# Turning two key blocks of the attention probabilities together, with four buffers and a lag of 12 slots

### Which function is being tuned?

```python
# mod = silu(c) @ wmod, cut into sa, ca, ga, sb, cb, gb
h = layernorm(x) * (1 + ca) + sa
q, k, v = rope(h @ wq), rope(h @ wk), h @ wv          # per head
s = (q / sqrt(DH)) @ (k / sqrt(DH)).T - 1e30 * causal_mask
o = softmax(s) @ v
x = x + ga * (o @ wo)
h = layernorm(x) * (1 + cb) + sb
x = x + gb * (relu(h @ W1 + b1) @ W2 + b2)
```

### Which lines change?

The blocks c+2 and c+3 are turned together in every second slot, ahead of the other work of that slot, where block c+1 was turned in every slot. `LAG` goes from 10 to 12 and the slots of the score rows, splits and output parts move by two as well. The turned blocks have four buffers in SBUF (the PSUM banks stay two). The first 512 columns of row block 6 are normalised by VectorE, as those of row block 7 were, and no longer by GpSimd. The output part of one slot goes behind that slot's value product.

```diff
-SCORE_SLOT = [-1, 0, 1, 3, 4, 6, 7, 9]
-LAG = 10
+SCORE_SLOT = [1, 2, 3, 5, 6, 8, 9, 11]
+LAG, TURNED = 12, 4
-Q_SPLIT, K_SPLIT, V_SPLIT, V_LOW = 0, 5, 3, 5
+Q_SPLIT, K_SPLIT, V_SPLIT, V_LOW = 2, 7, 5, 7
-FIRST_PARTS = {5: [0, 1], 8: [2, 3]}
-SECOND_PARTS = {11: [0, 1], 0: [2, 3]}
+FIRST_PARTS = {7: [0, 1], 10: [2, 3]}
+SECOND_PARTS = {1: [0, 1], 2: [2, 3]}
...
-        pT_hi = placed("pT_hi", PLACE["pT"], [P, 2, CW], F32R)
-        pT_lo = placed("pT_lo", PLACE["pT"] + 4, [P, 2, CW], F32R)
+        pT_hi = placed("pT_hi", PLACE["pT"], [P, TURNED, CW], F32R)
+        pT_lo = placed("pT_lo", PLACE["pT_lo"], [P, TURNED, CW], F32R)
...
                 if j == 0 and group == 1:
-                    pe.wait_ge(norm_done, NT * g + 7)
-                    pe.wait_ge(last_norm_done, g + 1)
+                    pe.wait_ge(norm_done, NT * g + 6)
+                    pe.wait_ge(last_norm_done, 2 * (g + 1))
...
-            for slot in range(8, LAST_SLOT + 1):
+            for slot in range(10, LAST_SLOT + 1):
                 c = slot - LAG
-                if 0 <= c + 1 < SLOTS * HEADS:
-                    turn_probs(c + 1)
-                if slot % SLOTS == 0:
+                if c % 2 == 0 and 0 <= c + 2 < SLOTS * HEADS:
+                    turn_probs(c + 2)
+                    turn_probs(c + 3)
+                if slot % SLOTS == 2:
                     parts(slot)
                 row(slot)
-                if slot % SLOTS > 0:
+                if slot % SLOTS > 2:
                     parts(slot)
                 if c >= 0:
                     attend(c)
+                if slot % SLOTS == 1:
+                    parts(slot)
...
-                if c >= 2:
-                    act.wait_ge(pv_done, c - 1)
+                if c >= TURNED:
+                    act.wait_ge(pv_done, c - TURNED + 1)
...
-                if 0 <= c + 1 < SLOTS * HEADS:
-                    turned_high(c + 1)
+                if 0 <= c + 2 < SLOTS * HEADS:
+                    turned_high(c + 2)
...
-                if i == NT - 1:
-                    dve.wait_ge(inv_done, NT * (g + 1))
+                if i >= NT - 2:
+                    dve.wait_ge(inv_done, NT * g + i + 1)
                     p = probs[:, p_column(i):p_column(i) + CW]
...
-                p = probs[:, p_column(i) + (CW if i == NT - 1 else 0):p_column(i + 1)]
+                p = probs[:, p_column(i) + (CW if i >= NT - 2 else 0):p_column(i + 1)]
```

More of the change, by code:

```diff
@@ L91, in scores_at @@
     return None
-FIRST_PARTS = {5: [0, 1], 8: [2, 3]}
-SECOND_PARTS = {11: [0, 1], 0: [2, 3]}
-LAST_AT = [3, 5, 7, 9]
+FIRST_PARTS = {7: [0, 1], 10: [2, 3]}
+SECOND_PARTS = {1: [0, 1], 2: [2, 3]}
+LAST_AT = [5, 7, 9, 11]
 def outputs_at(slot):
@@ L104, in outputs_at @@
         found += [(2 * (g - H), h, 1) for h in FIRST_PARTS[at]]
-    began = g if at >= 10 else g - 1
-    if H <= began < HEADS and at in SECOND_PARTS:
-        found += [(2 * (began - H) + 1, h, 0) for h in SECOND_PARTS[at]]
+    if H < g <= HEADS and at in SECOND_PARTS:
+        found += [(2 * (g - 1 - H) + 1, h, 0) for h in SECOND_PARTS[at]]
     if g == HEADS and at in LAST_AT:
@@ L790, in attend @@
                 three(pe, o_ps[1 - group][:, c0:], v[g % 2][:, j, 0, :], v[g % 2][:, j, 1, :],
-                      pT_hi[:, c % 2, c0:], pT_lo[:, c % 2, c0:], j == 0, j == 4 * group + 3).then_inc(pv_done, 1)
+                      pT_hi[:, c % TURNED, c0:], pT_lo[:, c % TURNED, c0:], j == 0, j == 4 * group + 3).then_inc(pv_done, 1)
             def output(u, h, bank_, groups, units):
@@ L858, in parts @@
                     g = slot // SLOTS
-                    output(u, h, bank_, 2 * (g - 1) + 1 if bank_ == 1 else 2 * g, u if u > 8 * (B - 1) else u - 1)
+                    output(u, h, bank_, 2 * (g - 1) + 1 if bank_ == 1 else 2 * (g - 1), u if u > 8 * (B - 1) else u - 1)
             modulation(0)
@@ L866, in _ @@
                     if n == CHUNKS - 1:
-                        row(s - 4)
+                        row(s - 2)
                     if n in (2, 5) and s == 1:
@@ L1002, in turned_high @@
                 act.wait_ge(pT_done, c + 1)
-                if c >= 2:
-                    act.wait_ge(pv_done, c - 1)
-                act.activation(pT_hi[:, c % 2, c0:], pT_ps[c % 2][:, c0:], ACT.Copy).then_inc(pT_hi_done, 1)
+                if c >= TURNED:
+                    act.wait_ge(pv_done, c - TURNED + 1)
+                act.activation(pT_hi[:, c % TURNED, c0:], pT_ps[c % 2][:, c0:], ACT.Copy).then_inc(pT_hi_done, 1)
             def attended_high(c):
@@ L1069, in normalised2 @@
                 if index == 0:
-                    act.wait_ge(pv_done, SLOTS * (HEADS - 1))
+                    act.wait_ge(pv_done, SLOTS * HEADS)
                     act.wait_ge(k_lo_made, HEADS)
@@ L1136, in _ @@
                     if n == CHUNKS - 1:
-                        slot_work(s - 4)
+                        slot_work(s - 2)
                 if n in (1, 4):
                     modulation(1 if n == 1 else 2)
-            for slot in range(8, LAST_SLOT + 1):
+            for slot in range(10, LAST_SLOT + 1):
                 slot_work(slot)
@@ L1326, in turned_low @@
                 dve.wait_ge(pT_hi_done, c + 1)
-                dve.tensor_tensor(pT_lo[:, c % 2, c0:], pT_ps[c % 2][:, c0:], pT_hi[:, c % 2, c0:].bitcast(F32),
+                if c == 0:
+                    dve.wait_ge(q_lo_made, 2)
+                    dve.wait_ge(k_lo_made, 2)
+                dve.tensor_tensor(pT_lo[:, c % TURNED, c0:], pT_ps[c % 2][:, c0:], pT_hi[:, c % TURNED, c0:].bitcast(F32),
                                   ALU.subtract).then_inc(pT_lo_done, 1)
@@ L1349, in slot_work @@
                 c = slot - LAG
-                if 0 <= c + 1 < SLOTS * HEADS:
-                    turned_low(c + 1)
+                if 0 <= c + 2 < SLOTS * HEADS:
+                    turned_low(c + 2)
                 unit = finished_at(slot)
```

### Where does the old version spend its time?

How to read it: one execution, slowest core, us unless ns; L and a number is a source line. 1 busy time by engine, 2 the same in 40 slices (tenths; PEclk the granted TensorE clock), 3 DMA queues, 4 the chain that set the end, 5 groups by cost and what they waited for, 6 DMA issues and landing times.

```text
span 2732.2 us, 34495 instructions
## 1 busy us (share of the span) xinstructions
PE 2630.3 (96%) x12424; PEld 2171.1 (79%) x12424; DVE 1647.3 (60%) x2810; ACT 1247.4 (46%) x2251; POOL 1272.8 (47%) x802
## 2 busy tenths in 40 slices
PE   3999999998999999999889999999999899999999
PEld 1787888877888888888777888888887688888887
DVE  4454455437777777777665544454534866677776
ACT  2333333337666666666433333333333544444443
POOL 2333334459777777777455544454544220011110
PEclk7999999999999999999999999999999999999999
DMA  5977888843333333333256546554565687777775
GB/s 179 224 182 154 176 185 186 171 131 93 113 110 114 112 112 113 108 110 115 90 196 220 185 170 226 198 192 166 209 246 206 210 280 250 240 245 248 256 254 173
DMA packets 260970, 488.08 MB, mean 179 GB/s; under 512 B 45744, under 2 KB 82864, under 8 KB 260800
## 3 DMA queue, kind: packets, MB, share of 16 engines
q1 hardware_dynamic: 260800, 485.89, 58.2%
HBM read 284.35 MB, written 201.46 MB: 178 GB/s over the span
## 4 chain that ended last, share of the span: by engine, by line
PE 83%; DVE 7%; POOL 3%; DMA 2%; ACT 2%; issue 1%; SPq 1%; DVEq 0%; ACTq 0%; POOLq 0%
PE banks L335 27%; PE banks L337 26%; PE banks L336 26%; PE banks L774 3%; DVE banks L1310 2%; DVE pT_lo L1327 1%; DMA ln_stats<-mean_rstd 1%; POOL probs L1597 1%; ACT pT_hi L1005 1%; DVE oT_lo L1337 1%; PE banks L697 1%; POOL w_s L1655 0%; POOL w L1655 0%; DMA qk_rows<-qk_stage 0%; DVE x_group L1410 0%
## 5 line engine op out<-in xcount | busy, mean ns | idle before, releaser
L1597 POOL TENSOR_SCALAR probs<-probs,inv_sum 128x512 f32<-128x512 f32 (+6 forms) x256 | 436.9, 1713 | 164.4 <-DVE inv_sum L1317 161.9
L1113 ACT ACTIVATE operand_hi<-operand 128x512 fp32r<-128x512 f32 x448 | 281.0, 632 | 323.5 <-PE banks L337 279.3
L1446 DVE TENSOR_TENSOR operand_lo<-operand,operand_hi 128x512 fp32r<-128x512 f32 x448 | 328.6, 754 | 162.2 <-ACT operand_hi L1113 159.2
L335 PE MATMUL banks<-h2T_hi,w_hi 128*128 128x512 f32 x1024 | 399.0, 390 | 2.1 <-DVE h2T_lo L1418 1.8
L337 PE MATMUL banks<-h2T_hi,w_lo 128*128 128x512 f32 x1024 | 399.1, 390 | 0.0
L336 PE MATMUL banks<-h2T_lo,w_hi 128*128 128x512 f32 x1024 | 399.1, 390 | 0.0
L335 PE MATMUL banks<-operand_hi,w_combo_hi 128*128 128x512 f32 x896 | 351.2, 392 | 14.7 <-DVE operand_lo L1446 14.4
L336 PE MATMUL banks<-operand_lo,w_combo_hi 128*128 128x512 f32 x896 | 349.6, 390 | 0.0
L337 PE MATMUL banks<-operand_hi,w_combo_lo 128*128 128x512 f32 x896 | 349.6, 390 | 0.0
L1090 ACT ACTIVATE a_stage<-banks,b_columns 128x512 f32<-128x512 f32 x256 | 173.1, 683 | 261.2 <-PE banks L337 246.7
L1327 DVE TENSOR_TENSOR pT_lo<-banks,pT_hi 128x512 fp32r<-128x512 f32 (+3 forms) x384 | 212.7, 554 | 114.1 <-ACT pT_hi L1005 114.0
(11 more groups left out here) (143 smaller groups left out, 5598.4 us busy)
## 6 DMA issues: line engine op xcount, KB each, us to landing
operand<-a_operands SPq DMA_DIRECT2D x224, 512.0 KB, 4.9
a_operands<-a_stage SPq DMA_DIRECT2D x64, 1024.0 KB, 4.7
a_operands<-a_stage SPq DMA_DIRECT2D x64, 768.0 KB, 3.5
qk_rows<-qk_stage SPq DMA_DIRECT2D x128, 256.0 KB, 4.1
xn<-in_x SPq DMA_DIRECT2D x16, 1024.0 KB, 6.1
xt<-in_xT SPq DMA_DIRECT2D x16, 1024.0 KB, 8.1
v_rows<-v_stage SPq DMA_DIRECT2D x64, 256.0 KB, 4.1
x_res<-in_xT SPq DMA_DIRECT2D x64, 256.0 KB, 2.6
```

The costliest lines, as they stand in the source:

```text
L335: pe.matmul(out, a_hi, b_hi, start=start, stop=False)
L1113: act.activation(op_hi[step % RINGS][:], operand[:, r % 4, step % 2, :], ACT.Copy).then_inc(op_hi_done, 1)
L1446: dve.tensor_tensor(op_lo[step % RINGS][:], operand[:, step // 2 % 4, step % 2, :], op_hi[step % RINGS][:].bitcast(F32), ALU.subtract).the ...
L1597: pool.tensor_scalar(p, p, inv_sum[:, g % 2, i:i + 1], None, ALU.mult).then_inc(norm_done, 1)
```

### How fast was the old version?

| | before |
|---|---|
| median of 3 runs | 2737.14 us (2732.99 to 2740.53) |
| profiled execution | 2733.99 us, span 2732.2 us |
| TensorE (PE) busy | 2630.3 us, 96% of the span |
| VectorE (DVE) busy | 1647.3 us, 60% |
| ScalarE (ACT) busy | 1247.4 us, 46% |
| GpSimd (POOL) busy | 1272.8 us, 47% |
| 760 to 840 us: PE, DVE, ACT, POOL busy | 78.94, 58.10, 52.02, 61.44 of 80 us |
| 1240 to 1320 us: PE, DVE, ACT, POOL busy | 78.23, 59.72, 51.20, 58.84 of 80 us |

### Faster or slower?

Change in run time: -0.3%.

The kernel takes 2727.35 us (2725.24 to 2729.03, 6 runs), against 2737.02 us before on the same chip: a ratio of 0.997 with a 95% interval of 0.996 to 0.998, 9.7 us faster.

The account below looks back on a forecast made before the run. The prediction took TensorE to set the attention stage's time, with only waits to win. About 21 us gone less 10 us given back made some 11 us faster, 2726 us, between 2714 and 2738 in 8 cases of 10.

Parts of the forecast that it names:

- The waits that go: TensorE's waits before a value product and behind a score row, both to vanish: 0.3 to 0.75 us per head.
- The upper end: 0.75 us per head: about 0.5 us before the value product plus 0.25 us at the output product.
- the lower end: 0.3 us per head: 0.22 us shown idle before the value product, some 0.1 us at the output product.
- the two waits: Value product after four transposes (0.22 to about 0.5 us) and output product behind a score row (0.1 to 0.25 us).
- What is given back: New TensorE waits at the last score row and at a pair's PSUM bank, 10 us in all.
- the second block of a pair waiting for its PSUM bank: Bank freed late by ScalarE and VectorE: 0 to 0.4 us per head, say 0.15, or 5 us.
- the sum: The forecast's total: about 21 us gone, 10 us given back, some 11 us faster.
- The last row: Its normalised half just fits where outputs lie between; the first four heads wait about 1.3 us each, 5 us.
- The 2 us for eight transposes in a row: Turning blocks in pairs, eight transposes in a row instead of twice four, saves perhaps 2 us.
- the two terms of 5 us each: Given back: 5 us in the first four heads at the last score row, 5 us at the pair's PSUM bank.
- 10 to 24: Microseconds gained over 32 heads from the vanished waits of 0.3 to 0.75 us per head.

### Why was the prediction right, and which of its terms were off?

**The main cause.** In the steady heads (26 that have output products) TensorE waited for VectorE at two places: about 0.5 us before the value product of block 4 (0.85 us from the start of four transposes to it, where four transposes elsewhere take 0.35), and 0.25 us before an output product that stood behind a score row (0.37 us between two starts whose pace is 0.12). Turning every block at least two slots ahead, together with the output part behind the value product, takes both away. With these two things, their four buffers and lag, and GpSimd's work as before, a head falls from 23.44 to 22.65 us with pairs and to 22.66 us with single blocks, so 0.79 us; the change as made reaches 23.05 us, because it also gave VectorE half of row block 6, which costs 0.40 us per head. 0.39 us over 26 heads is 10.2 us; the medians differ by 9.7.

**The waits that go.** The prediction put them at 0.3 to 0.75 us per head; 0.79 us was there to be had. The upper end, worked out from the starts, was nearly right, and the lower end, from the idle time shown, too low: the profile showed 0.22 us idle where the starts leave 0.5, since the modelled ends of the transposes cover the rest.

**The output part needs the earlier turning.** The prediction added up the two waits as if each went by itself. The kernel before with the output part moved alone took 2752.1 us, 13 us more than its own before: block 1 was then waited for instead (0.83 us between starts). The change with the output part put back took 2745.8 us, 7 us more than its own before; but there VectorE also had half of row block 6 ahead of the low half that the output part waits for (0.59 us between starts), so whether the earlier turning gains anything alone is not shown.

**What is given back in the steady heads was mis-sized and misplaced.** The prediction charged 0.15 us per head for the second block of a pair waiting for its PSUM bank, beside the query and value splits. In the steady heads the bank was the place, but at block 3 near the end of the head, with 0.38 us in one head (0.66 us from start to start against 0.28 when it does not wait), and the cause was the half row that the change hands to VectorE: an instruction of 0.97 us, for which the sum had no term at all. It took twice the 0.49 us that the same instruction takes for row block 7; by an estimate from the rows, at 0.49 us the low half that frees the bank would have been done near 1037.5, just ahead of the transposes at 1037.61, so by this estimate the loss hangs on the slowing. No run varied that by itself. With that half back on GpSimd the kernel took 2720.7 us, 0.9935 of before, against 0.997 for the change. When single blocks avoided the bank, the loss did not go: an output part then waited for the low half of the attention output behind the same VectorE instruction, and a head still took 23.05 us. Outside the steady heads the bank made TensorE wait 6.3 us in the first four heads and 7.6 in the last two, where the kernel before waited 8.3 and 6.1 us for turned blocks.

**The last row.** The prediction said that the normalised half of a head's last score row would just fit where outputs lie between, and would cost 1.3 us in each of the first four heads. Both came out: it fits (ready at 1041.16, first transpose at 1041.31), and the profile shows four such waits of 1.3 us, 5.2 us in all. From the last row of the first head to that of the fifth the change takes 84.84 us (607.38 to 692.22) instead of 83.05 (609.13 to 692.18), 1.8 us more and not 5: these heads had 8.3 us of waits for turned blocks before and have 6.3 us of waits for the bank now. The rest of the difference is not worked out.

**The 2 us for eight transposes in a row,** which the prediction let the pairs save over twice four, are not there. At one place of the head eight transposes take 0.79 us to the next start, at the next 0.89 (1045.10 to 1045.99), and four take 0.35; the matmul behind either starts its successor after 0.31 instead of 0.23. So eight cost 0.87 us or more, against 0.86 for twice four. The runs agree for the steady heads, 22.65 us with pairs and 22.66 without. In the last head the pairs cost some 2.4 us (29.53 and 29.06 us against 27.10 and 26.60 with single blocks), a term that the sum did not have.

So the forecast of 2726 us met 2727 us with totals that nearly agree: about 21 us were said to go and 10 to come back, where in the steady heads some 20.5 us went (26 times 0.79) and 10.4 came back (26 times 0.40). That the waits go, and nearly how much, was foreseen. That 10 us come back is luck: in the steady heads they come from the half row on VectorE, which the sum left out, and not from the two terms of 5 us each. The prediction does not say how 21 us, with the 2 us of the pairs, comes out of 10 to 24, whose middle is 17. The match of the times is closer than the trace supports, too: with the first four heads (1.8 us more) and the last (2.1 us more) the profiled pair gains 6.2 us from the last score row of the first head to that of the last head (719.85 to 713.60 us), where the medians differ by 9.7; the interval of the ratio spans some 5.5 to 11 us.

### What carries over to other kernels?

Where a fast engine goes through a fixed order of slots, look at which low half or bank each instruction reads, and at how many slots ahead it was started: here one more slot of lead, with the output part behind the value product, removed 0.79 us per steady head, and grouping the transposes nothing. Moves that remove waits on the same queue should be tried together too; the output part moved alone only shifted the wait, and cost 13 us. Before work is moved to an engine that is busy 73% of the steady stretch (351.85 of 480 us for VectorE before), look at what stands behind it in that queue at that moment, not at its mean load: 0.97 us in the wrong place cost 0.40 us per head. Look at the first and the last heads apart from the steady ones: the pairs, worth nothing in the steady heads, cost 2.4 us in the last, and the half row, which cost 0.40 us per steady head, saved 2.7 us over the first four.

### What did the runs show of the hardware?

The same VectorE instruction, 512 columns of probabilities times a column, took 0.97 us for row block 6 and 0.49 us for row block 7 in the same head. GpSimd's instructions beside them in the kernel after:

```profile
1034.40 2.21 POOL L1602 TENSOR_SCALAR probs<-probs,inv_sum 128x768 f32<-128x768 f32 x1
```

```profile
1040.73 1.86 POOL L1602 TENSOR_SCALAR probs<-probs,inv_sum 128x512 f32<-128x512 f32 x1 [2.74 <-DVE inv_sum L1319]
```

The slow one (1035.91 to 1036.88) began while GpSimd was in a multiplication that ended at 1036.61; the quick one (1040.67) began 0.06 us ahead of GpSimd's. In this run all 30 that took 0.89 us or more began inside a GpSimd instruction, and 31 of the 34 quick ones (0.48 or 0.49 us) began 0.06 us ahead of one. The Trainium skill, "GPSIMD Engine Reference", section "1. Specifications", says that the two engines share their interfaces to SBUF and that GpSimd contends with some VectorE instructions, those with two SBUF inputs or in a mode with two ports. The slow ones agree with this, at twice the time, though the profile does not show in which mode they ran; the quick ones overlapped GpSimd too and were not slowed, so which engine begins first may matter. But the order does not settle it alone, since three quick ones also began inside a GpSimd instruction, one of them with 1.16 us of it still to come:

```profile
605.27 2.40 POOL L1602 TENSOR_SCALAR probs<-probs,inv_sum 128x768 f32<-128x768 f32 x1 [3.01 <-DVE inv_sum L1319]
```

```profile
606.51 0.49 DVE L1323 TENSOR_SCALAR probs<-probs,inv_sum 128x512 f32<-128x512 f32 x1
```

GpSimd's spans in a profile are rough, and no run here varied the order by itself, so the cause of the slowing stays open. The trace also shows the granted clock of TensorE at 0.50 (1.2 GHz) for 3.4 us after an idle time of 2.05 us, in the last head of the kernel after, with 0.43 us per matmul of 512 columns instead of 0.23. Not every such wait is followed by that: in the kernel before, a wait of 2.73 us ahead of 1340.65 left the granted clock at 1.00.
